# A layer's first keys rotated ahead of the last FFN pair's second residual addition, with a root of their own

## The chip, the cores and the metric

One core of one Trainium2 chip runs the whole program. It has five engines with a queue each: TensorE (PE in the profile, with its weight loads as PEld), VectorE (DVE), ScalarE (ACT), GpSimd (POOL) and SyncE (SP), which issues the DMAs. The time is that of one launch on the device, in microseconds (us); less is better.

## The reference

A transformer block with differential attention and a quantized linear layer, a second block with plain attention, and then a stack of six layers on 8 sequences of 512 rows of 128 channels. The change touches the stack alone:

```
def attn_layer(x, Wqkv, qs, ksc, Wo):
    q, k, v = jnp.split(x @ Wqkv, 3, -1)          # 16 heads of 64
    q = l2norm(q) * qs
    k = l2norm(k) * ksc
    q = q * cos * scale + rotate_half(q) * sin * scale
    k = k * cos / scale + rotate_half(k) * sin / scale
    out = local_attention(q, k, v)                # windows of 32, the one before included
    return out @ Wo

for i in range(DEPTH):                            # 6
    x = attn_layer(shift_tokens(x), ...) + x
    x = ffn_layer(shift_tokens(x), ...) + x
```

`l2norm` divides each head's row of 64 by its length, so each row of 128 positions needs 16 roots for the keys and 16 for the queries.

## The kernel before

The kernel is written engine by engine, with semaphores between the engines; the order of each engine's instructions is the order of the code. A layer has two parts. In the attention part 32 tiles of 128 rows (8 sequences of 4) pass through a pipeline three tiles deep: `tiles` calls `slot(front, mid, back, order)` for each, where `front` is the tile whose keys and queries are rotated, `mid` the one whose keys and queries are transposed, and `back` the one whose scores, softmax and output are made. The layer's first tile enters with `order` 1, the second with 2, all later ones with 3; 5 and 4 are the last two.

For a front tile the work goes around like this. PE multiplies the rows by the weights for K, V and Q into PSUM. ACT squares K and Q into the tile `ls_r`. DVE multiplies K and Q by the table of cosines (`ls_a`, L1802) and their halves by the table of sines (`ls_q`, L1807, two instructions), sums the squares to norms (`ls_ss`, L1812: 16 columns for K, 16 for Q), bounds them from below by a maximum (L1861) and makes a first guess of the inverse root on the bits (L1863). POOL adds cosines and sines of K (L1324), refines the roots of both in 13 small steps (L1336 to L1341, the first of which halves and negates the norms), scales K (L1344), adds Q (L1347) and scales Q (L1349). PE then transposes K (L1515) and Q (L1551), ACT copies both back to SBUF, and PE makes the scores (L1455). For a layer's first tile DVE itself refines the roots, in nine steps on 32 columns (L1879 to L1881), and POOL only waits for them.

The FFN part works on pairs of sequences: `layer(p, more)` for four pairs. At the end of a pair DVE adds the outputs to the stream, once for each sequence of the pair (L1914). In the last pair PE already multiplies the next layer's first rows: K between the outputs of the two sequences, Q behind them (L1407), into PSUM banks of their own (`K_EARLY`, `Q_EARLY`), and ACT squares K there (L1657). The V product of the first tile (L1544) waits until both residuals are added. The next layer's tables are ready by then (`s_tab`).

Of the kernel before, what the change touches and what calls it, by code (L numbers as in the profile page):

```python
# [11 lines left out]
ALU = mybir.AluOpType  # L12
ACT = mybir.ActivationFunctionType
AX = mybir.AxisListType

P = 128
# [6 lines left out]
H = 16  # L23
# [61 lines left out]
def program(nc, x, consts, wqkv0, wproj0, wff0, rows0, wqkv1, wo1, wqkv, wo, qkscale, w1, w2, cols, b2, out):  # L85
    with ExitStack() as outer:
# [111 lines left out]
        with ExitStack() as ctx:  # L198
# [54 lines left out]
            with ExitStack() as c2:  # L253
                def sem(name):
                    return scoped(both, "a0_" + name)
# [887 lines left out]
        with ExitStack() as ctx:  # L1143
# [40 lines left out]
            s_rdk, s_rdq, s_rs, s_nw = sem("k_norms"), sem("q_norms"), sem("rsqrt_first"), sem("rsqrt_steps")  # L1184
            s_fr = sem("rsqrt_steps_first_tile")
            s_ck, s_cq, s_nk, s_nq = sem("k_rotated"), sem("q_rotated"), sem("k_normal"), sem("q_normal")
# [7 lines left out]
            f_ch = sem("f_chain")  # L1194
            NP = 13
            NF = 8 + NRS
# [103 lines left out]
            def _(pool):  # L1300
# [7 lines left out]
                pool.memset(kT[:, :, 0:WIN], 0.0).then_inc(s_zero, 1)  # L1308
                pool.memset(nw[:, 0, :], -0.5).then_inc(s_zero, 1)
                pool.memset(nw[:, 1, :], 1.5).then_inc(s_zero, 1)  # L1310
                pool.wait_ge(s_zero, 7)
                v4 = lambda z: z[:, :].rearrange("p (a h e) -> p a h e", a=2, h=H)

                def whole(l, last):
                    def slot(front, mid, back, order):
                        if front:
                            b, t, n = front
                            n, q = l * TILES + n + 1, t % 2
                            y, h, u = rn[:, q, :], nw[:, 2, :], nw[:, 3, :]
                            scale = lambda a: rn[:, q, a * H:a * H + H].unsqueeze(2).to_broadcast([P, H, DH])  # L1320
                            a4, b4 = v4(A[q]), v4(SW)
                            pool.wait_ge(s_ak, n)
                            pool.wait_ge(s_bk, n)
                            pool.tensor_tensor(a4[:, 1], a4[:, 1], b4[:, 1], ALU.add).then_inc(s_ck, 1)  # L1324
                            step = [0]

                            def link(ins):
                                step[0] += 1
                                ins.then_inc(s_nw, 1)
                                pool.wait_ge(s_nw, (n - 1) * NP + step[0])  # L1330

                            if order == 1:
                                pool.wait_ge(s_nw, n * NP)
                            else:
                                pool.wait_ge(s_rs, 2 * n)
                                link(pool.tensor_tensor(h, ss[:, q, :], nw[:, 0, :], ALU.mult))  # L1336
                                for _ in range(3):
                                    link(pool.tensor_tensor(u, y, y, ALU.mult))
                                    link(pool.tensor_tensor(u, u, h, ALU.mult))
                                    link(pool.tensor_tensor(u, u, nw[:, 1, :], ALU.add))  # L1340
                                    link(pool.tensor_tensor(y, y, u, ALU.mult))  # L1341
                                assert step[0] == NP
                            pool.wait_ge(s_ck, n)
                            pool.tensor_tensor(a4[:, 1], a4[:, 1], scale(1), ALU.mult).then_inc(s_nk, 1)  # L1344
                            pool.wait_ge(s_aq, n)
                            pool.wait_ge(s_bq, n)
                            pool.tensor_tensor(a4[:, 0], a4[:, 0], b4[:, 0], ALU.add).then_inc(s_cq, 1)  # L1347
                            pool.wait_ge(s_cq, n)
                            pool.tensor_tensor(a4[:, 0], a4[:, 0], scale(0), ALU.mult).then_inc(s_nq, 1)  # L1349
# [393 lines left out]
            def _(dve):  # L1743
                for s in range(2):
                    dve.wait_ge(s_xl[s], PAIRS)
                    dve.wait_ge(f_xt[s], 1)
                dve.wait_ge(s_res, 1)

                def whole(l, last):
# [41 lines left out]
                    def slot(front, mid, back, order):  # L1791
# [7 lines left out]
                        def cosines(a, at, done):  # L1799
                            src = banks(at, 2).rearrange("p (h e) -> p h e", e=DH)  # L1800
                            tab = TC[:, ft, a, :].unsqueeze(1).to_broadcast([P, H, DH])
                            nc.vector.tensor_tensor(v4(A[fq])[:, a], src, tab, ALU.mult).then_inc(done, 1)  # L1802

                        def sines(a, at, done):
                            src = banks(at, 2).rearrange("p (h e) -> p h e", e=DH)
                            for lo, hi in ((0, h2), (h2, 0)):
                                ins = nc.vector.tensor_tensor(v4(SW)[:, a, :, lo:lo + h2], src[:, :, hi:hi + h2],  # L1807
                                                              TS[:, ft, a, lo:lo + h2].unsqueeze(1).to_broadcast([P, H, h2]), ALU.mult)
                            ins.then_inc(done, 1)

                        def norms(a, done):
                            nc.vector.tensor_reduce(ss[:, fq, a * H:a * H + H], v4(SQ)[:, a], AX.X, ALU.add).then_inc(done, 1)  # L1812

                        if back:
                            for a in range(2):
# [6 lines left out]
                                                        top.unsqueeze(2).to_broadcast([P, H // 2, 2 * WIN]), ALU.subtract).then_inc(s_sub, 1)  # L1822
                        if front:
                            dve.wait_ge(s_tab, l + 1)
                            dve.wait_ge(s_sqk, nf)
                            cosines(1, K_BANK if order > 1 else K_EARLY, s_ak)
                            if order > 1:
                                dve.wait_ge(s_ck, nf - 1)
                            sines(1, K_BANK if order > 1 else K_EARLY, s_bk)
                        def residual(b, t, n):  # L1830
# [23 lines left out]
                        if front:  # L1854
                            norms(1, s_rdk)
                            dve.wait_ge(s_sqq, nf)
                            norms(0, s_rdq)
                            dve.wait_ge(s_rdk, nf)
                            dve.wait_ge(s_rdq, nf)
                            norm = ss[:, fq, :]  # L1860
                            nc.vector.tensor_scalar(norm, norm, 1e-24, None, ALU.max).then_inc(s_rs, 1)  # L1861
                            dve.wait_ge(s_rs, 2 * nf - 1)
                            nc.vector.tensor_scalar(rn[:, fq, :].bitcast(I32), norm.bitcast(I32), -0.5, float(0x5F3759DF),  # L1863
                                                    ALU.mult, ALU.add).then_inc(s_rs, 1)
                            if order == 1:
                                dve.wait_ge(s_rs, 2 * nf)
                                y, u = rn[:, fq, :], rf[:, :]
                                done = [0]

                                def rlink(ins):  # L1870
                                    done[0] += 1
                                    if done[0] == 9:
                                        ins.then_inc(s_nw, NP)
                                    else:
                                        ins.then_inc(s_fr, 1)
                                        dve.wait_ge(s_fr, l * 8 + done[0])

                                for _ in range(3):
                                    rlink(nc.vector.tensor_tensor(u, y, y, ALU.mult))  # L1879
                                    rlink(nc.vector.scalar_tensor_tensor(out=u, in0=u, scalar=-0.5, in1=norm, op0=ALU.mult, op1=ALU.mult))  # L1880
                                    rlink(nc.vector.scalar_tensor_tensor(out=y, in0=u, scalar=1.5, in1=y, op0=ALU.add, op1=ALU.mult))  # L1881
                            if order > 1:
                                dve.wait_ge(s_cq, nf - 1)
                            sines(0, Q_BANK if order > 1 else Q_EARLY, s_bq)
                        if order == 5:
                            centred(0)
                        if back and order != 5:
                            residual(b, t, n)
                        if front:
                            cosines(0, Q_BANK if order > 1 else Q_EARLY, s_aq)  # L1890

                    tiles(dve, lambda: None, slot, lambda b: None, lambda b: None)
                    nc.vector.memset(mx[:, 0:1], 0.0).then_inc(free_attn, 1)
                    def layer(p, more):
# [14 lines left out]
                        for s in range(2):  # L1909
# [4 lines left out]
                            nc.vector.tensor_tensor(to, bank(s, 0).rearrange("p (t d) -> p t d", t=NT),  # L1914
                                                    R[s][:, T:2 * T].rearrange("p (t d) -> p t d", t=NT), ALU.add).then_inc(s_xl[s], 1)

                    if last:
# [44 lines left out]
```

## Time and profile before

| what | us |
|---|---|
| median of 3 runs | 4312.94 (4312.39 to 4323.16) |
| the profiled execution | 4308.45 |
| its span, first to last instruction | 4306.6 |
| PE busy | 4052.7 (94%) |
| DVE busy | 3353.2 (78%) |
| POOL busy | 2620.8 (61%) |
| ACT busy | 2358.7 (55%) |

The profiled execution is one execution with the profiler on; the times of the runs are taken without it. Busy times overlap, and an engine that is busy for 94% of the span on average may still stand for some microseconds at one place, again at each of the six layers.

### The profile page before, as it was taken

To read this page: it belongs to the slowest core of one execution; us is meant where nothing else is said; L and a number is where in the kernel's file an instruction comes from. 1 tells how busy PE (TensorE), PEld (TensorE's weight loads), DVE (VectorE), ACT (ScalarE), POOL (GpSimd) and SP (SyncE) were. 2 spreads that over 40 slices of the span, in tenths; PEclk is the share of its full clock that TensorE was granted. 3 is DMA by queue.
4 is the path that set the end of the run, shared out by engine and by line. 5 is a ranking of instruction groups with operands and counts; after the bars stand their busy time and mean duration, and the time that the engine had idled before them with its cause. 6 is when DMAs were issued, how large, how long until landed. Compare 5 with 4: busy or idle time off the path is not lost. (4 is left out here: it accounts for less than half of the span.)

```text
span 4306.6 us, 164017 instructions
## 1 busy us (share of the span) xinstructions
PE 4052.7 (94%) x68417; PEld 2645.7 (61%) x68417; DVE 3353.2 (78%) x5648; ACT 2358.7 (55%) x3366; POOL 2620.8 (61%) x3609
## 2 busy tenths in 40 slices
PE   4988999989999999999999999999999999999998
PEld 2554333357776577765776666767667676667665
DVE  7786888868787778886888777887778877777786
ACT  3654777745555455554555545555445555455553
POOL 5552111157875477773878737787457875477772
PEclk9998999999999999999999999999999999999999
DMA  2323111123332133321333213333123322133330
GB/s 76 86 80 79 53 53 59 51 63 78 78 83 66 50 78 80 82 65 47 80 83 78 75 32 87 81 77 78 51 64 83 77 78 72 39 76 81 80 77 21
DMA packets 216795, 298.57 MB, mean 69 GB/s; under 512 B 44241, under 2 KB 110801, under 8 KB 215377
## 3 DMA queue, kind: packets, MB, share of 16 engines
q1 hardware_dynamic: 216144, 288.46, 25.4%
q8 instruction: 583, 9.55, 0.9%
q14 instruction: 68, 0.55, 0.0%
HBM read 58.13 MB, written 14.68 MB: 17 GB/s over the span
## 5 line engine op out<-in xcount | busy, mean ns | idle before, releaser
L1657 ACT ACTIVATE ls_r<-PS 128x1024 f32<-128x1024 f32 x192 | 196.7, 1024 | 741.0 <-PE PS L1471 714.7
L1802 DVE TENSOR_TENSOR ls_a<-PS,TC 128x1024 f32<-128x1024 f32 x384 | 467.8, 1220 | 66.2 <-ACT ls_r L1657 63.6
L1812 DVE TENSOR_REDUCE ls_ss<-ls_r 128x16 f32<-128x1024 f32 x384 | 465.9, 1215 | 64.1 <-ACT ls_r L1690 64.1
L1324 POOL TENSOR_TENSOR ls_a<-ls_a,ls_q 128x1024 f32<-128x1024 f32 x192 | 453.8, 2364 | 97.0 <-DVE ls_q L1807 97.0
L1807 DVE TENSOR_TENSOR ls_q<-PS,TS 128x512 f32<-128x512 f32 x768 | 491.6, 682 | 0.0
L1347 POOL TENSOR_TENSOR ls_a<-ls_a,ls_q 128x1024 f32<-128x1024 f32 x192 | 457.0, 2380 | 2.6 <-DVE ls_a L1802 2.6
L1571 PE MATMUL PS<-WO,ls_r 128*128 128x128 f32 x3072 | 400.3, 284 | 0.5 <-ACT ls_r L1700 0.5
L1690 ACT ACTIVATE ls_r<-PS 128x1024 f32<-128x1024 f32 x186 | 190.9, 1026 | 375.6 <-PE PS L1538 375.6
L1344 POOL TENSOR_TENSOR ls_a<-ls_a,ls_rn 128x1024 f32<-128x1024 f32 x192 | 365.3, 1903 | 29.2 <-DVE ls_rn L1881 14.6
L1538 PE MATMUL PS<-WQ,ls_xsT 128*128 128x512 f32 x744 | 380.2, 635 | 0.0
L1571 PEld LDWEIGHTS PS<-WO,ls_r 128*128 128x128 f32 x3072 | 364.6, 195 | 18.2 <-ACT ls_r L1700 1.9
L1349 POOL TENSOR_TENSOR ls_a<-ls_a,ls_rn 128x1024 f32<-128x1024 f32 x192 | 365.6, 1904 | 15.0
L1471 PE MATMUL PS<-WQ,ls_xsT 128*128 128x512 f32 x744 | 367.3, 616 | 2.2 <-DVE XL L1833 1.4
L1481 PE MATMUL PS<-WQ,ls_xsT 128*128 128x512 f32 x744 | 349.6, 592 | 0.0
L1067 DVE TENSOR_REDUCE mxs<-PS 128x2 f32<-128x1024 f32 x256 | 306.0, 1221 | 46.4 <-PE PS L921 44.1
L1002 ACT ACTIVATE PT<-PS 128x512 f32<-128x512 f32 x512 | 282.0, 599 | 108.9 <-PE PS L930 102.7
L1531 PE MATMUL PS<-ls_vb,ls_q 64*32 64x65 f32 x24576 | 286.6, 226 | 34.1 <-issue 28.0
L1455 PE MATMUL PS<-ls_kT,ls_qT 64*32 64x64 f32 x24576 | 318.0, 225 | 0.0
L1819 DVE TENSOR_REDUCE ls_mx<-PS 128x8 f32<-128x512 f32 x384 | 263.4, 686 | 65.2 <-PE PS L1455 60.9
L1455 PEld LDWEIGHTS PS<-ls_kT,ls_qT 64*32 64x32 f32 x24576 | 280.3, 105 | 50.0 <-issue 43.4
L1848 DVE RECIPROCAL ls_rc<-PS 128x14 f32<-128x14 f32 x192 | 47.2, 246 | 335.5 <-PE PS L1531 335.5
L1531 PEld LDWEIGHTS PS<-ls_vb,ls_q 64*32 64x32 f32 x24576 | 259.7, 105 | 72.2 <-issue 71.9
(271 smaller groups left out, 8489.2 us busy)
## 6 DMA issues: line engine op xcount, KB each, us to landing
ls_vb<-ls_vt SPq DMA_DIRECT2D x1152, 130.0 KB
ls_vb<-ls_vt SPq DMA_DIRECT2D x672, 65.0 KB
QT<-scratch SPq DMA_DIRECT2D x576, 32.0 KB
KT<-scratch SPq DMA_DIRECT2D x576, 32.0 KB
scratch<-WQ SPq DMA_DIRECT2D x96, 128.0 KB, 1.9
ls_xs<-XL SPq DMA_DIRECT2D x42, 256.0 KB, 3.2
WQ<-wqkv SPq DMA_DIRECT2D x6, 1536.0 KB, 6.4
ls_vb<-ls_vz SPq DMA_DIRECT2D x96, 65.0 KB
```

Source lines behind the costliest of these rows:

```text
L1324: pool.tensor_tensor(a4[:, 1], a4[:, 1], b4[:, 1], ALU.add).then_inc(s_ck, 1)
L1344: pool.tensor_tensor(a4[:, 1], a4[:, 1], scale(1), ALU.mult).then_inc(s_nk, 1)
L1347: pool.tensor_tensor(a4[:, 0], a4[:, 0], b4[:, 0], ALU.add).then_inc(s_cq, 1)
L1349: pool.tensor_tensor(a4[:, 0], a4[:, 0], scale(0), ALU.mult).then_inc(s_nq, 1)
L1455: ins = pe.matmul(banks(S_BANK[a])[WIN * w:WIN * w + WIN, i * 2 * WIN:(i + 1) * 2 * WIN], qT[r, i, WIN * w:WIN * w + WIN], kT[r, i, k0:k0 ...
L1471: ins = pe.matmul(banks(K_BANK + c), rows, WQ[:, INNER + c * 512:INNER + c * 512 + 512], start=True, stop=True)
L1531: ins = pe.matmul(o[WIN * w:WIN * w + WIN, at:at + DH + 1], PRT[r, i * P + WIN * w:i * P + WIN * w + WIN], VB[q][r, w, i, :], start=True, ...
L1538: ins = pe.matmul(banks(Q_BANK + c), rows, WQ[:, c * 512:c * 512 + 512], start=True, stop=True)
L1571: ins = pe.matmul(banks(W_BANK)[:, 0:D], YT[:, i * P:i * P + P], WO[:, i, :], start=(i == 0), stop=(i == INNER // P - 1))
L1802: nc.vector.tensor_tensor(v4(A[fq])[:, a], src, tab, ALU.mult).then_inc(done, 1)
L1807: ins = nc.vector.tensor_tensor(v4(SW)[:, a, :, lo:lo + h2], src[:, :, hi:hi + h2], TS[:, ft, a, lo:lo + h2].unsqueeze(1).to_broadcast([P, ...
L1812: nc.vector.tensor_reduce(ss[:, fq, a * H:a * H + H], v4(SQ)[:, a], AX.X, ALU.add).then_inc(done, 1)
```

## The change

Four things are done:

1. DVE's cosines and sines of a layer's first K tile (`first_keys`) stand ahead of the second residual addition of the previous layer's last pair; for the first layer they stand ahead of the loop over layers, where they stood before in effect.
2. The first tile's root is split. K's norms, guess and nine steps (`first_roots`, 16 columns) come first, with a semaphore of their own (`s_kf`) that POOL's scaling of K waits for; then DVE rotates Q; then come Q's norms and Q's root, and POOL's scaling of Q waits for that.
3. In every tile the maximum on DVE also multiplies by -0.5, and the guess takes another constant for that.
4. So POOL's first small step falls away in every tile but the first of a layer: 12 steps (`NP`) instead of 13. They read the halved norms from `ls_ss`.

```diff
-            NP = 13
+            NP = 12
...
                             if order == 1:
-                                pool.wait_ge(s_nw, n * NP)
+                                pool.wait_ge(s_kf, l + 1)
                             else:
                                 pool.wait_ge(s_rs, 2 * n)
-                                link(pool.tensor_tensor(h, ss[:, q, :], nw[:, 0, :], ALU.mult))
...
                             pool.tensor_tensor(a4[:, 0], a4[:, 0], b4[:, 0], ALU.add).then_inc(s_cq, 1)
+                            if order == 1:
+                                pool.wait_ge(s_nw, n * NP)
                             pool.wait_ge(s_cq, n)
...
+                def halved(x):
+                    return nc.vector.tensor_scalar(x, x, 1e-24, -0.5, ALU.max, ALU.mult)
...
+                def first_keys(l):
+                    dve.wait_ge(s_tab, l + 1)
+                    dve.wait_ge(s_sqk, l * TILES + 1)
+                    cosines_of(0, 1, K_EARLY, s_ak)
+                    sines_of(0, 1, K_EARLY, s_bk)
+
+                def first_roots(l):
+                    nf = l * TILES + 1
+                    norms_of(0, 1, s_rdk)
+                    dve.wait_ge(s_rdk, nf)
+                    x, y, u = ss[:, 0, H:2 * H], rn[:, 0, H:2 * H], rf[:, H:2 * H]
+                    halved(x).then_inc(s_fr, 1)
+                    dve.wait_ge(s_fr, l * 18 + 1)
+                    guessed(y, x).then_inc(s_fr, 1)
+                    dve.wait_ge(s_fr, l * 18 + 2)
+                    refined(l, y, x, u, 2, s_kf, 1)
+
+                first_keys(0)
...
                         if front:
-                            norms(1, s_rdk)
-                            dve.wait_ge(s_sqq, nf)
+                            if order == 1:
+                                first_roots(l)
+                                dve.wait_ge(s_sqq, nf)
+                                sines(0, Q_EARLY, s_bq)
+                                cosines(0, Q_EARLY, s_aq)
+                            else:
+                                norms(1, s_rdk)
+                                dve.wait_ge(s_sqq, nf)
                             norms(0, s_rdq)
...
+                            if not more and not last and s == 0:
+                                first_keys(l + 1)
```

On DVE, at the end of a layer and the start of the next, the program had the two residuals (L1914), a memset, the loop's branch, and then the first tile's K cosines, K sines, norms and maximum:

```order
-L1914 TENSOR_TENSOR XL<-PS,ls_r 128x512 x2
-L1922 MEMSET ls_mx 128x1
-L1924 REGISTER_ALU
-L1924 COMPARE_AND_BRANCH
-L1802 TENSOR_TENSOR ls_a<-PS,TC 128x1024
-L1807 TENSOR_TENSOR ls_q<-PS,TS 128x16x32 x2
-L1812 TENSOR_REDUCE ls_ss<-ls_r 128x16 x2
-L1861 TENSOR_SCALAR ls_ss<-ls_ss 128x32
```

At the same place of the changed program (line numbers are those of the changed kernel: L1959 the residual, L1754 cosines, L1759 sines, L1764 norms, L1767 the maximum):

```order
+L1959 TENSOR_TENSOR XL<-PS,ls_r 128x512
+L1791 REGISTER_ALU
+L1792 ISA
+L1754 TENSOR_TENSOR ls_a<-PS,TC 128x1024
+L1759 TENSOR_TENSOR ls_q<-PS,TS 128x16x32 x2
+L1959 TENSOR_TENSOR XL<-PS,ls_r 128x512
+L1969 MEMSET ls_mx 128x1
+L1971 REGISTER_ALU
+L1971 COMPARE_AND_BRANCH
+L1764 TENSOR_REDUCE ls_ss<-ls_r 128x16
+L1767 TENSOR_SCALAR ls_ss<-ls_ss 128x16
+L1770 TENSOR_SCALAR ls_rn<-ls_ss 128x16
```

K's cosines and sines moved between the two residuals, and behind the branch stands K's root alone. Behind the ninth step of that root, also on DVE, come now the Q sines and cosines, Q's norms, and Q's own maximum, guess and steps:

```order
+L1782 SCALAR_TENSOR_TENSOR ls_rn<-ls_rf,ls_rn 128x16
+L1759 TENSOR_TENSOR ls_q<-PS,TS 128x16x32 x2
+L1754 TENSOR_TENSOR ls_a<-PS,TC 128x1024
+L1764 TENSOR_REDUCE ls_ss<-ls_r 128x16
+L1767 TENSOR_SCALAR ls_ss<-ls_ss 128x16
+L1770 TENSOR_SCALAR ls_rn<-ls_ss 128x16
```

Before, the one root's last step was followed by the Q sines and by two sets of cosines, Q's of the first tile and K's of the second; now eleven small instructions more stand between the Q cosines and the second tile.

## Rows read from the trace of the kernel before

**Rows 1.** PE's waits, whole run: line, releaser, us in total, times, longest.

```profile
PE PS L1515 <- DVE ls_a L1802: 18.6, 6, 3.5
...
PE PS L1551 <- POOL ls_a L1349: 8.6, 7, 1.7
```

**Rows 2.** Busy time (x instructions) in a stretch inside the first layer's attention.

```profile
core 0: us, PE busy (x) PEld busy (x) DVE busy (x) ACT busy (x) POOL busy (x), PEclk, DMA share, GB/s
940.00:1360.00 420.00, 414.52 (x9078) 295.09 (x9076) 338.02 (x540) 233.05 (x327) 333.60 (x479) 1.00 0.30 78
```

**Rows 3.** Time line of DVE at the second layer's start: start, duration, instruction, [idle before].

```profile
1453.07 0.69 DVE L1914 TENSOR_TENSOR XL<-PS,ls_r 128x512 f32<-128x512 f32 x1 [3.71 <-PE PS L1612]
...
1453.82 1.23 DVE L1802 TENSOR_TENSOR ls_a<-PS,TC 128x1024 f32<-128x1024 f32 x1
...
1456.15 2.33 DVE L1812 TENSOR_REDUCE ls_ss<-ls_r 128x16 f32<-128x1024 f32 x2
...
1458.59 0.18 DVE L1861 TENSOR_SCALAR ls_ss<-ls_ss 128x32 f32<-128x32 f32 x1
...
1460.91 0.19 DVE L1881 SCALAR_TENSOR_TENSOR ls_rn<-ls_rf,ls_rn 128x32 f32<-128x32 f32 x1
1461.02 1.28 DVE L1807 TENSOR_TENSOR ls_q<-PS,TS 128x512 f32<-128x512 f32 x2
...
1462.21 2.35 DVE L1802 TENSOR_TENSOR ls_a<-PS,TC 128x1024 f32<-128x1024 f32 x2
...
1470.72 1.28 DVE L1807 TENSOR_TENSOR ls_q<-PS,TS 128x512 f32<-128x512 f32 x2
```

**Rows 4.** Time line of POOL at the same place.

```profile
1456.38 2.36 POOL L1324 TENSOR_TENSOR ls_a<-ls_a,ls_q 128x1024 f32<-128x1024 f32 x1 [17.47 <-DVE ls_q L1807]
...
1461.18 1.91 POOL L1344 TENSOR_TENSOR ls_a<-ls_a,ls_rn 128x1024 f32<-128x1024 f32 x1 [2.44 <-DVE ls_rn L1881]
...
1465.95 1.90 POOL L1349 TENSOR_TENSOR ls_a<-ls_a,ls_rn 128x1024 f32<-128x1024 f32 x1
```

**Rows 5.** Time line of ACT and PE at the same place.

```profile
1450.33 1.02 ACT L1657 ACTIVATE ls_r<-PS 128x1024 f32<-128x1024 f32 x1 [4.48 <-PE PS L1407]
...
1455.06 1.98 PE L1544 MATMUL PS<-WQ,ls_xsT 128*128 128x512 f32 x4 [0.38 <-issue]
...
1463.53 1.84 PE L1515 MATMUL PS<-CT,ls_a 128*128 128x128 f32 x8 [3.06 <-DVE ls_a L1802]
...
1467.99 1.07 PE L1551 MATMUL PS<-CT,ls_a 128*128 128x128 f32 x8
...
1470.50 1.59 PE L1455 MATMUL PS<-ls_kT,ls_qT 64*32 64x64 f32 x128
```

**Rows 6.** Stretches as in rows 2, at two layers' starts; the granted clock is third from the end.

```profile
1464.00:1465.00 1.00, 1.00 (x7) 1.00 (x6) 1.00 (x2) 0.00 (x0) 1.00 (x1) 0.50 0.91 223
...
3163.95:3164.95 1.00, 0.55 (x3) 0.58 (x4) 1.00 (x2) 0.00 (x0) 0.57 (x1) 0.50 0.41 100
...
3168.95:3169.95 1.00, 1.00 (x3) 0.47 (x3) 0.00 (x0) 0.16 (x1) 1.00 (x1) 0.50 0.64 206
```

**Rows 7.** A small DVE instruction (ns min/median/max), and one beside POOL's adds.

```profile
L111 DVE TENSOR_SCALAR ls_fs<-ls_fs x24: 171/172/1200, 1368.9 to 4269.3; 128x8 int32<-128x8 int32 x24
...
4229.63 2.49 POOL L1370 TENSOR_TENSOR ls_r<-ls_r,X 128x512 f32<-128x512 f32 x2
...
4230.96 1.19 DVE L111 TENSOR_SCALAR ls_fs<-ls_fs 128x8 int32<-128x8 int32 x1
```

**Rows 8.** Time line of POOL at the first layer's start.

```profile
892.34 2.36 POOL L1324 TENSOR_TENSOR ls_a<-ls_a,ls_q 128x1024 f32<-128x1024 f32 x1 [9.78 <-DVE ls_q L1807]
```

**Rows 9.** Time line of POOL, PE and DVE at the first layer's end of attention.

```profile
1349.95 0.25 POOL L1336 TENSOR_TENSOR ls_nw<-ls_ss,ls_nw 128x32 f32<-128x32 f32 x1 [1.64 <-DVE ls_rn L1863]
1350.28 0.24 POOL L1338 TENSOR_TENSOR ls_nw<-ls_rn 128x32 f32<-128x32 f32 x1
...
1360.62 1.06 PE L1551 MATMUL PS<-CT,ls_a 128*128 128x128 f32 x8 [1.48 <-POOL ls_a L1349]
...
1364.58 0.69 DVE L1819 TENSOR_REDUCE ls_mx<-PS 128x8 f32<-128x512 f32 x1 [0.68 <-PE PS L1455]
```

More of the change, by code:

```diff
@@ L1184, in program @@
             s_rdk, s_rdq, s_rs, s_nw = sem("k_norms"), sem("q_norms"), sem("rsqrt_first"), sem("rsqrt_steps")
-            s_fr = sem("rsqrt_steps_first_tile")
+            s_fr, s_kf = sem("rsqrt_steps_first_tile"), sem("k_roots_first_tile")
             s_ck, s_cq, s_nk, s_nq = sem("k_rotated"), sem("q_rotated"), sem("k_normal"), sem("q_normal")
@@ L1308, in _ @@
                 pool.memset(kT[:, :, 0:WIN], 0.0).then_inc(s_zero, 1)
-                pool.memset(nw[:, 0, :], -0.5).then_inc(s_zero, 1)
                 pool.memset(nw[:, 1, :], 1.5).then_inc(s_zero, 1)
-                pool.wait_ge(s_zero, 7)
+                pool.wait_ge(s_zero, 6)
                 v4 = lambda z: z[:, :].rearrange("p (a h e) -> p a h e", a=2, h=H)
@@ L1318, in slot @@
                             n, q = l * TILES + n + 1, t % 2
-                            y, h, u = rn[:, q, :], nw[:, 2, :], nw[:, 3, :]
+                            y, h, u = rn[:, q, :], ss[:, q, :], nw[:, 3, :]
                             scale = lambda a: rn[:, q, a * H:a * H + H].unsqueeze(2).to_broadcast([P, H, DH])
@@ L1747, in _, with cosines_of, sines_of @@
                 dve.wait_ge(s_res, 1)
+                v4 = lambda z: z[:, :].rearrange("p (a h e) -> p a h e", a=2, h=H)
+                h2 = DH // 2
+                def cosines_of(ft, a, at, done):
+                    src = banks(at, 2).rearrange("p (h e) -> p h e", e=DH)
+                    tab = TC[:, ft, a, :].unsqueeze(1).to_broadcast([P, H, DH])
+                    nc.vector.tensor_tensor(v4(A[ft % 2])[:, a], src, tab, ALU.mult).then_inc(done, 1)
+                def sines_of(ft, a, at, done):
+                    src = banks(at, 2).rearrange("p (h e) -> p h e", e=DH)
+                    for lo, hi in ((0, h2), (h2, 0)):
+                        ins = nc.vector.tensor_tensor(v4(SW)[:, a, :, lo:lo + h2], src[:, :, hi:hi + h2],
+                                                      TS[:, ft, a, lo:lo + h2].unsqueeze(1).to_broadcast([P, H, h2]), ALU.mult)
+                    ins.then_inc(done, 1)
@@ new lines, in norms_of, with guessed @@
+                def norms_of(fq, a, done):
+                    nc.vector.tensor_reduce(ss[:, fq, a * H:a * H + H], v4(SQ)[:, a], AX.X, ALU.add).then_inc(done, 1)
+                def halved(x):
+                    return nc.vector.tensor_scalar(x, x, 1e-24, -0.5, ALU.max, ALU.mult)
+                def guessed(y, x):
+                    return nc.vector.tensor_scalar(y.bitcast(I32), x.bitcast(I32), -0.5, float(0x5F3759DF - 2 ** 30 - 2 ** 22),
+                                                   ALU.mult, ALU.add)
@@ new lines, in refined @@
+                def refined(l, y, x, u, before, sem_, count):
+                    ops = []
+                    for i in range(3):
+                        for j in range(3):
+                            if j == 0:
+                                ins = nc.vector.tensor_tensor(u, y, y, ALU.mult)
+                            elif j == 1:
+                                ins = nc.vector.tensor_tensor(u, u, x, ALU.mult)
+                            else:
+                                ins = nc.vector.scalar_tensor_tensor(out=y, in0=u, scalar=1.5, in1=y, op0=ALU.add, op1=ALU.mult)
+                            if (i, j) == (2, 2):
+                                ins.then_inc(sem_, count)
+                            else:
+                                ins.then_inc(s_fr, 1)
+                                before += 1
+                                dve.wait_ge(s_fr, l * 18 + before)
@@ L1799, in cosines @@
                         def cosines(a, at, done):
-                            src = banks(at, 2).rearrange("p (h e) -> p h e", e=DH)
-                            tab = TC[:, ft, a, :].unsqueeze(1).to_broadcast([P, H, DH])
-                            nc.vector.tensor_tensor(v4(A[fq])[:, a], src, tab, ALU.mult).then_inc(done, 1)
+                            cosines_of(ft, a, at, done)
                         def sines(a, at, done):
[L1805 to L1809, printed above, removed]
+                            sines_of(ft, a, at, done)
                         def norms(a, done):
-                            nc.vector.tensor_reduce(ss[:, fq, a * H:a * H + H], v4(SQ)[:, a], AX.X, ALU.add).then_inc(done, 1)
+                            norms_of(fq, a, done)
                         if back:
@@ L1822, in slot @@
                                                         top.unsqueeze(2).to_broadcast([P, H // 2, 2 * WIN]), ALU.subtract).then_inc(s_sub, 1)
-                        if front:
+                        if front and order > 1:
                             dve.wait_ge(s_tab, l + 1)
                             dve.wait_ge(s_sqk, nf)
[L1826 to L1829, printed above, removed]
+                            cosines(1, K_BANK, s_ak)
+                            dve.wait_ge(s_ck, nf - 1)
+                            sines(1, K_BANK, s_bk)
                         def residual(b, t, n):
@@ L1854, in slot @@
                         if front:
-                            norms(1, s_rdk)
-                            dve.wait_ge(s_sqq, nf)
+                            if order == 1:
[3 more added lines that the diff above has]
+                                cosines(0, Q_EARLY, s_aq)
+                            else:
+                                norms(1, s_rdk)
+                                dve.wait_ge(s_sqq, nf)
                             norms(0, s_rdq)
@@ L1859, in slot @@
                             dve.wait_ge(s_rdq, nf)
-                            norm = ss[:, fq, :]
-                            nc.vector.tensor_scalar(norm, norm, 1e-24, None, ALU.max).then_inc(s_rs, 1)
+                            cols_ = slice(0, 2 * H if order > 1 else H)
+                            x, y = ss[:, fq, cols_], rn[:, fq, cols_]
+                            halved(x).then_inc(s_rs, 1)
                             dve.wait_ge(s_rs, 2 * nf - 1)
-                            nc.vector.tensor_scalar(rn[:, fq, :].bitcast(I32), norm.bitcast(I32), -0.5, float(0x5F3759DF),
-                                                    ALU.mult, ALU.add).then_inc(s_rs, 1)
+                            guessed(y, x).then_inc(s_rs, 1)
                             if order == 1:
                                 dve.wait_ge(s_rs, 2 * nf)
[L1867 to L1881, printed above, removed]
+                                refined(l, y, x, rf[:, 0:H], 10, s_nw, NP)
                             if order > 1:
                                 dve.wait_ge(s_cq, nf - 1)
-                            sines(0, Q_BANK if order > 1 else Q_EARLY, s_bq)
+                                sines(0, Q_BANK, s_bq)
                         if order == 5:
@@ L1888, in slot @@
                             residual(b, t, n)
-                        if front:
-                            cosines(0, Q_BANK if order > 1 else Q_EARLY, s_aq)
+                        if front and order > 1:
+                            cosines(0, Q_BANK, s_aq)
                     tiles(dve, lambda: None, slot, lambda b: None, lambda b: None)
```

## The prediction, made before the changed kernel was run

> **What bounds the kernel now.** I read the waits of the engines first, then the time line of the place where one layer ends and the next begins, engine by engine. Inside a layer's attention TensorE (PE) sets the pace: it is busy for 414.52 of 420 us in the middle of a layer, against 338.02 for VectorE (DVE) and 333.60 for GpSimd (POOL) [rows 2]; POOL's chain of small steps even waits 1.64 us for DVE before it starts [rows 9]. What the change touches is therefore worth something only where PE stands still: 18.6 us in six waits for the first tile's K transposes (L1515), one at each of the six layers' starts, and 8.6 us in seven waits for Q transposes behind POOL's last scaling (L1551) [rows 1]; that last wait stands at a layer's end [rows 9].
>
> The start of the second layer is read in [rows 3 to 5]; I call the tile in work "first" and the one behind it "second". ACT's squares of K end at 1450.33 + 1.02 = 1451.35, but DVE takes the K cosines up only at 1453.82, since the second residual, which stands ahead of them, waits for PE until 1453.07. POOL adds at 1456.38, then waits for the root of both norms until 1461.18; PE waits 3.06 us and gets the K transposes at 1463.53, the Q transposes at 1467.99 and the scores at 1470.50. DVE begins the second tile's Q sines at 1470.72. The reader should see that these are one chain that PE can't overtake: DVE, POOL, PE, ACT, and DVE again.
>
> **K ahead of the second residual.** The K cosines can start at 1451.38, 2.44 us earlier, so POOL's first add starts at 1453.94 instead of 1456.38. This holds for five layers; in the first layer nothing is there to be passed, and its add stays where it is, at 892.34 [rows 8]. The second residual is pushed back: K cosines and sines keep DVE for 1456.15 - 1453.82 = 2.33, so it starts at 1453.71 instead of 1453.07 and ends at 1454.40. Behind it waits PE's V product, which begins at 1455.06 [rows 5], so I cost the delay at nothing; if that cover were gone it would be 0.64. DVE's memset for the FFN weights' DMAs moves by the same 0.64 and is needed a layer later.
>
> **The two roots.** Before, one root for 32 columns: from the norms' maximum at 1458.59 to the last step at 1460.91, 2.32 us, eleven instructions [rows 3]. After, two roots of eleven instructions each with 16 columns. No row shows 16 columns; a last step of 32 columns takes 0.19 [rows 3] and an instruction of 8 columns 0.17 [rows 7], so the saving lies between nothing and 11 x 0.02 = 0.22. I take 0.2 (16 columns stand nearer to 8): 2.12 per root.
>
> **The price that the diff doesn't show.** Each root begins with a DVE instruction of one SBUF input and a constant (the maximum times -0.5). Such an instruction of 8 columns takes 0.17 at the median and 1.20 at the most [rows 7]; the row of 1.19 began at 4230.96 and ended at 4232.15, 0.03 after POOL's two adds, which ran from 4229.63 for 2.49 us. So it was held until POOL had finished. Before, the maximum at 1458.59 came when POOL's add (1456.38 + 2.36 = 1458.74) was as good as over. After the change both roots start while POOL is in a 2.36-us add: K's root beside K's add, Q's root beside Q's add. The Trainium skill, page "SBUF — State Buffer", section "Who interferes with whom", speaks against the change in the same way: VectorE and GpSimd share a pair of SBUF ports, whoever starts first keeps it for the whole instruction, and a tensor_scalar that reads and writes SBUF can take it. By that rule the sum is the -1.4 below, by the unheld median it would be the first rival's -9.9.
>
> With a for the start of POOL's first K add: K norms end and the maximum stands ready before a + 2.36, is held to a + 2.39, and so counts as if begun at a + 2.21. Last step a + 4.33; Q sines a + 4.44 (0.11 behind the last step, as 1460.91 to 1461.02); POOL's K scaling a + 4.60 (0.27 behind, as 1460.91 to 1461.18; before a + 4.80), 1.91 long. Q cosines a + 5.63 (1.19 behind the sines), ending a + 6.86; PE's K transposes a + 6.95 (before a + 7.15), POOL's Q add a + 6.93 to 9.29. Q norms, 1.15 behind the cosines, end at a + 7.99 and the maximum could go at a + 8.1: it is held to a + 9.32 and counts from 9.14. Last step a + 11.26, POOL's Q scaling a + 11.53 (before a + 9.57). Now the second tile: K cosines a + 11.37, sines, K norms 2.33 later at a + 13.70, Q norms 1.12 behind them without a wait (ACT's squares for them follow the Q product, which PE reaches 3 us earlier), maximum, guess, Q sines at a + 16.46 (2.33 for the two norms, 0.11, 0.31 for maximum and guess). Before it was 1470.72 - 1456.38 = 14.34. So this stretch is 2.1 us **longer** than before (1.9 to 2.5 with the bounds of the narrower steps), and five layers begin it 2.44 **earlier**: 0.3 us earlier there, 2.1 later in the first layer.
>
> **One POOL step fewer in 186 tiles.** A step is 1350.28 - 1349.95 = 0.33 us [rows 9]. Inside a layer POOL has that time to spare, worth nothing. At a layer's end PE waits 1.48 us for the scaling behind this chain, ACT, the scores and DVE's maxima follow at once (DVE idle 0.68 for PE), and the layer's FFN begins behind them: 0.33 for each of six layers, 2.0 us.
>
> **PE's clock.** PE's gap moves: K transposes at 1453.94 + 6.95 = 1460.9 nearly join the work before them (it ended at 1463.53 - 3.06 = 1460.47), the Q product follows them until about 1463.8 (an estimate: four matmuls as in the V product, 1.98 [rows 5]), and Q transposes come at a + 13.5 = 1467.5. That is a gap of 3.7 us. Behind the 3.06 of before the granted clock stood at 0.50, that is 1.2 GHz [rows 6], and was back when the Q transposes took 1.07 at 1467.99. A like stretch now would cover the Q transposes (0.8 more, as L1515's 1.84 against 1.07) and leave the scores at 1470.0 to 1470.8, done by 1472.4 (1.59 long); DVE comes out of its Q cosines only at a + 17.65 + 1.23 = 1472.8. Hidden, so I take nothing; if the scores themselves ran at half, they would end at 1474.0 and cost 1.2 per start.
>
> **Sum.** 5 x (-0.3) + 2.1 - 2.0 = -1.4 us. The profiled execution took 4308.45 (span 4306.6), which gives 4307.0; the median of the three runs, 4312.94, stands 4.5 above it, and the same difference gives 4311.5. No change of under 0.3% (12.9 us) can be told from none here.
>
> **Rivals.** *The hold doesn't bite* (POOL's add of this shape lets the root through). Then the two roots begin 0.38 and 1.04 earlier, 1.42 in all: -1.7 at five starts, +0.7 in the first layer, -2.0 at the ends, -9.9 together: 4303.0. For it speaks that no row shows POOL's 1024-column add holding a 16-column instruction; against it the row that was held to within 0.03. Chance 0.12. *PE's clock decides, and the kernel is slower.* The place is the scores of the first tile behind the new gap. At the fifth layer's start the clock was at 0.50 from 3163.95 to 3169.95 [rows 6], 6.0 us. With 1.2 lost at six starts the sum is +5.8 (4318.7); with stretches of 6.0 us, half of each lost but for 0.4 of slack, 2.6 at each start, +14.2 (4327.1). It decides from 2.4 us at every start ((12.9 + 1.4) / 6). Against it: at the second layer's start the stretch was over within 4.5 us (1463.53 to 1467.99). Chance 0.13, 0.05 of it beyond 0.3%. The forecast keeps 0.75.
>
> **Range.** From the first rival's 4303 to the second's milder form, rounded up for the spread of the runs: 4303 to 4320. Faster by over 0.3% would need more than the first rival gives: 0.04. Slower by over 0.3%: 0.06. Within: 0.90.
>
> **What would show it.** Right: at the starts of layers two to six the K cosines stand ahead of the second residual; the first instruction of each root is several times its 0.18 and ends with POOL's add; PE's wait at L1515 shrinks from 3.06 to under 1 and a longer one appears ahead of the Q transposes; the first layer's second tile is about 2 us later; PE's wait at each layer's end is 0.33 shorter. Wrong: unheld roots of 2.1 us (faster), or scores at a clock of 0.50 (slower), or PE's V product waiting for the second residual.

## The result and the profile after

The changed kernel takes 4322.98 us (median of 12 runs, 4317.18 to 4326.23) against 4313.04 for the kernel before (12 runs, 4307.78 to 4323.16): ratio 1.002, 95% interval 1.0011 to 1.0029. It is slower by 0.2%. The forecast was 4311.5, with a range of 4303 to 4320.

The profiled execution of the changed kernel took 4321.74. The head of its page (span; then busy time, share and instructions of each engine):

```profile
span 4319.9 us, 163790 instructions
PE 4056.6 (94%) x68417; PEld 2648.9 (61%) x68417; DVE 3374.6 (78%) x5714; ACT 2358.9 (55%) x3366; POOL 2573.7 (60%) x3422
```

The span is 13.3 us longer (the medians differ by 9.9: the profiled execution before lay 4.6 below its median, this one 1.2), and the busy times hardly tell where. PE's waits in the whole run (line, releaser, us in total, times, longest), which answer to [rows 1]:

```profile
PE PS L1551 <- POOL ls_a L1349: 29.0, 12, 3.9
...
PE PS L1515 <- DVE ls_a L1754: 5.2, 2, 2.8
```

The wait for the first K transposes has all but gone (5.2 us in two waits, 18.6 in six before), and a longer one has come for the Q transposes: 29.0 in twelve, of which six stand at layers' starts. The time line of VectorE at the second layer's start, to be held against [rows 3] (start, duration, instruction, [idle before]):

```profile
1457.97 1.23 DVE L1754 TENSOR_TENSOR ls_a<-PS,TC 128x1024 f32<-128x1024 f32 x1 [2.01 <-ACT ls_r L1657]
1459.11 1.28 DVE L1759 TENSOR_TENSOR ls_q<-PS,TS 128x512 f32<-128x512 f32 x2
1460.30 0.68 DVE L1959 TENSOR_TENSOR XL<-PS,ls_r 128x512 f32<-128x512 f32 x1
...
1462.16 0.75 DVE L1767 TENSOR_SCALAR ls_ss<-ls_ss 128x16 f32<-128x16 f32 x1
1462.95 0.18 DVE L1770 TENSOR_SCALAR ls_rn<-ls_ss 128x16 int32<-128x16 int32 x1
...
1468.57 1.24 DVE L1767 TENSOR_SCALAR ls_ss<-ls_ss 128x16 f32<-128x16 f32 x1
1469.84 0.17 DVE L1770 TENSOR_SCALAR ls_rn<-ls_ss 128x16 int32<-128x16 int32 x1
...
1472.10 1.23 DVE L1754 TENSOR_TENSOR ls_a<-PS,TC 128x1024 f32<-128x1024 f32 x1
...
1479.70 0.69 DVE L1873 TENSOR_REDUCE ls_mx<-PS 128x8 f32<-128x512 f32 x1
...
1484.35 1.23 DVE L1754 TENSOR_TENSOR ls_a<-PS,TC 128x1024 f32<-128x1024 f32 x1 [1.90 <-ACT ls_r L1657]
```

K's cosines stand ahead of the second residual. Both roots open with an instruction that takes 0.75 and 1.24 where the next one of the same size takes 0.18. The last line is the third tile's K cosines, which wait 1.90 us for ACT's squares; before they waited for nothing (1475.70 in the rows further down). POOL at the same place:

```profile
1460.53 2.35 POOL L1323 TENSOR_TENSOR ls_a<-ls_a,ls_q 128x1024 f32<-128x1024 f32 x1 [15.05 <-DVE ls_q L1759]
1465.08 1.90 POOL L1342 TENSOR_TENSOR ls_a<-ls_a,ls_rn 128x1024 f32<-128x1024 f32 x1 [2.20 <-DVE ls_rn L1782]
1467.41 2.36 POOL L1345 TENSOR_TENSOR ls_a<-ls_a,ls_q 128x1024 f32<-128x1024 f32 x1 [0.43 <-DVE ls_a L1754]
1472.04 1.90 POOL L1349 TENSOR_TENSOR ls_a<-ls_a,ls_rn 128x1024 f32<-128x1024 f32 x1 [2.27 <-DVE ls_rn L1782]
```

The adds end at 1462.88 and 1469.77; the two held instructions end at 1462.91 and 1469.81. Now PE, against [rows 5]:

```profile
1467.44 1.06 PE L1515 MATMUL PS<-CT,ls_a 128*128 128x128 f32 x8 [0.38 <-issue]
1468.34 1.88 PE L1538 MATMUL PS<-WQ,ls_xsT 128*128 128x512 f32 x4
1474.09 1.94 PE L1551 MATMUL PS<-CT,ls_a 128*128 128x128 f32 x8 [3.87 <-POOL ls_a L1349]
1477.15 0.61 PE L1448 MATMUL PS<-winb,selb 64*128 64x512 bf16 x2 [1.12 <-ACT ls_qT L1693]
1477.69 2.06 PE L1455 MATMUL PS<-ls_kT,ls_qT 64*32 64x64 f32 x128
1479.67 3.58 PE L1471 MATMUL PS<-WQ,ls_xsT 128*128 128x512 f32 x4
1483.09 1.88 PE L1481 MATMUL PS<-WQ,ls_xsT 128*128 128x512 f32 x4
```

The K transposes take 1.06 where they took 1.84; but behind the gap of 3.87 the Q transposes take 1.94 (1.07 before), the scores 2.06 (1.59) and the third tile's K product (L1471) 3.58, where it took 1.96 before. ACT squares the third tile's keys only when that product is done:

```profile
1483.29 1.02 ACT L1657 ACTIVATE ls_r<-PS 128x1024 f32<-128x1024 f32 x1 [6.20 <-PE PS L1471]
```

The same product and the third tile's K cosines in the kernel before:

```profile
1472.45 1.96 PE L1471 MATMUL PS<-WQ,ls_xsT 128*128 128x512 f32 x4 [0.36 <-issue]
1475.70 1.21 DVE L1802 TENSOR_TENSOR ls_a<-PS,TC 128x1024 f32<-128x1024 f32 x1
```

The granted clock (third figure from the end) in stretches of 1 us of the changed kernel tells why:

```profile
1470.00:1471.00 1.00, 0.22 (x1) 0.00 (x0) 0.83 (x6) 0.74 (x1) 0.00 (x0) 1.00 0.60 133
1474.00:1475.00 1.00, 0.91 (x5) 0.94 (x6) 1.00 (x2) 0.00 (x0) 0.33 (x1) 0.50 0.72 181
...
1481.00:1482.00 1.00, 1.00 (x2) 0.36 (x2) 0.97 (x3) 0.00 (x0) 0.92 (x2) 0.50 0.00 0
1483.00:1484.00 1.00, 1.00 (x4) 0.43 (x3) 0.00 (x0) 0.71 (x1) 1.00 (x2) 1.00 0.00 0
```

From about 1472.7 to 1482.9 the clock stands at 0.50, that is 1.2 GHz: it falls inside the gap and is back some 10 us later. It is so at five of the six starts; at the fifth layer's it is back after about 7. Before it was about 3.4 us at five starts and 6.8 at the fifth layer's. Added up over 45 stretches of 1 us from each of the six starts, what the clock fell short of 1.00 makes about 12 us before and about 29 after.

Where the 13.3 us lie, added up over the six layers, after minus before, counted from each layer's first K add:

| stretch | us |
|---|---|
| first K add to the first tile's score maximum | +13.7 |
| from there to the third tile's K cosines | +11.2 |
| from there to the last tile's Q scaling | -0.8 |
| last Q scaling to the next layer's first K add, five times | -9.0 |
| ahead of the stack and behind it | -1.8 |

The first two rows repeat from start to start. The others are of one execution each and known less well: ahead of the stack, where the change does nothing, the kept executions differ by up to 3.6 us from the one before, and the third row of the kernels below lies between -4.2 and +10.5.

### The profile page after: what moved, and what is told of

It reads as the page before. It is cut to its first block and busy times, and to the rows that moved or that the text cites. A ratio compares the mean times of both kernels' runs of the same rounds, so it can differ in the third digit from the quotient of the medians.

```text
span 4319.9 us, 163790 instructions
## 1 busy us (share of the span) xinstructions
PE 4056.6 (94%) x68417; PEld 2648.9 (61%) x68417; DVE 3374.6 (78%) x5714; ACT 2358.9 (55%) x3366; POOL 2573.7 (60%) x3422
## 5 line engine op out<-in xcount | busy, mean ns | idle before, releaser
L1657 ACT ACTIVATE ls_r<-PS 128x1024 f32<-128x1024 f32 x192 | 196.7, 1024 | 750.0 <-PE PS L1471 723.6
L1754 DVE TENSOR_TENSOR ls_a<-PS,TC 128x1024 f32<-128x1024 f32 x384 | 468.0, 1219 | 85.4 <-ACT ls_r L1657 80.5
L1764 DVE TENSOR_REDUCE ls_ss<-ls_r 128x16 f32<-128x1024 f32 x384 | 465.8, 1214 | 50.6 <-ACT ls_r L1690 50.6
L1759 DVE TENSOR_TENSOR ls_q<-PS,TS 128x512 f32<-128x512 f32 x768 | 491.4, 681 | 0.0
L1336 POOL TENSOR_TENSOR ls_nw<-ls_rn 128x32 f32<-128x32 f32 x558 | 134.1, 240 | 478.6 <-DVE ls_rn L1770 449.5
L1471 PE MATMUL PS<-WQ,ls_xsT 128*128 128x512 f32 x744 | 375.6, 628 | 0.7
```

The lines of the kernel that those rows point to most:

```text
L1471: ins = pe.matmul(banks(K_BANK + c), rows, WQ[:, INNER + c * 512:INNER + c * 512 + 512], start=True, stop=True)
L1754: nc.vector.tensor_tensor(v4(A[ft % 2])[:, a], src, tab, ALU.mult).then_inc(done, 1)
```

## The experiments

**One root again.** The changed kernel with K still ahead of the residual, but one 32-column root behind both norms and the Q rotation behind it, as before.

```diff
-                            if order == 1:
-                                first_roots(l)
-                                dve.wait_ge(s_sqq, nf)
-                                sines(0, Q_EARLY, s_bq)
-                                cosines(0, Q_EARLY, s_aq)
-                            else:
-                                norms(1, s_rdk)
-                                dve.wait_ge(s_sqq, nf)
+                            norms(1, s_rdk)
+                            dve.wait_ge(s_sqq, nf)
                             norms(0, s_rdq)
...
-                                refined(l, y, x, rf[:, 0:H], 10, s_nw, NP)
+                                refined(l, y, x, rf[:, :], 0, s_nw, NP)
+                                sines(0, Q_EARLY, s_bq)
+                                cosines(0, Q_EARLY, s_aq)
```

> The changed kernel with one root of 32 columns again behind both norms, ahead of the Q rotation, and POOL's K scaling waiting for it; K's cosines and sines stay ahead of the second residual and POOL keeps 12 steps. Theory (the split does the harm: each root's first instruction is held by POOL's add, and PE's clock falls in the longer gap): the root starts behind POOL's first add, its first instruction takes 0.18 us, PE's wait for the K transposes falls from 3.06 to about 1.5, the starts of five layers come 1.5 us earlier and six layer ends 0.33: 9 us faster than before, ratio 0.998. Rival (K ahead of the residual does the harm, since the V product waits for the later second residual): not faster than before, 1.000 to 1.002.

Measured: 4301.19 (8 runs), ratio to before 0.997, interval 0.9959 to 0.998. It beats both kernels. Its second layer's start, VectorE and then PE (line numbers are two less than in the changed kernel):

```profile
1458.76 0.18 DVE L1765 TENSOR_SCALAR ls_ss<-ls_ss 128x32 f32<-128x32 f32 x1
...
1468.89 1.47 DVE L1765 TENSOR_SCALAR ls_ss<-ls_ss 128x32 f32<-128x32 f32 x1
```

```profile
1463.69 1.06 PE L1513 MATMUL PS<-CT,ls_a 128*128 128x128 f32 x8 [1.40 <-DVE ls_a L1752]
...
1468.16 1.06 PE L1549 MATMUL PS<-CT,ls_a 128*128 128x128 f32 x8 [1.69 <-POOL ls_a L1347]
1470.34 0.39 PE L1446 MATMUL PS<-winb,selb 64*128 64x512 bf16 x2 [1.12 <-ACT ls_qT L1691]
1470.66 1.48 PE L1453 MATMUL PS<-ls_kT,ls_qT 64*32 64x64 f32 x128
```

```profile
1467.00:1477.00 10.00, 6.96 (x150) 4.13 (x150) 8.87 (x12) 3.62 (x5) 8.73 (x16) 1.00 0.50 123
```

PE's standstill falls into two gaps of 1.40 and 1.69 instead of one of 3.87; at this start and three others the clock stays at 1.00, and what falls short of it at all six makes 3.4 us. The first root isn't held, since POOL's add is over by then; the second tile's maximum is (1.47).

**Constant and twelve steps alone.** The kernel before with parts 3 and 4 of the change only; K is rotated behind the residual, and there is one root.

```diff
-            NP = 13
+            NP = 12
...
-                            nc.vector.tensor_scalar(norm, norm, 1e-24, None, ALU.max).then_inc(s_rs, 1)
+                            halved(x).then_inc(s_rs, 1)
```

> The kernel before with the factor -0.5 in DVE's maximum and 12 steps on POOL instead of 13, nothing else: K is rotated behind the second residual, one root. Theory: 0.33 us at each of six layers' ends, 2 us faster, ratio 0.9995, and nothing inside the layers. Rival (the slower time comes from the 186 tiles inside the layers, as POOL now reads the norms that DVE writes in place): 8 to 10 us slower, 1.002.

Measured: 4311.36 (12 runs), ratio 0.9995, interval 0.9986 to 1.0003. A gain of 2 us is inside that interval, and so is none; a loss that could explain +9.9 is not. The trace shows it at the place where it was expected: PE's wait at the first layer's end, 1.48 before [rows 9], is 0.93, shorter by 0.55 where one step is 0.33:

```profile
1360.59 1.06 PE L1549 MATMUL PS<-CT,ls_a 128*128 128x128 f32 x8 [0.93 <-POOL ls_a L1347]
```

**The gap filled.** The changed kernel, but PE makes the Q product of each layer's second tile three times over, into the same banks, so that the same wait for POOL finds it at work.

```diff
-                                for c in range(2):
+                                for c in (0, 1) * (3 if order == 2 else 1):
```

> The changed kernel with PE's Q product of each layer's second tile made three times over (the same values, eight matmuls more, 3.8 us of PE work in the gap ahead of the first Q transposes). Theory (the clock is about half of the loss): the granted clock stays at 1.00 from the K transposes to the fourth product, the third tile comes 1.5 to 2 us earlier at each start, 9 to 12 us faster than the changed kernel, about level with the kernel before, ratio 0.999 to 1.000. Rival (the hold alone makes the loss, the half-speed work is hidden): the clock is back and the time stays at 1.002.

Measured: 4314.42 (11 runs), ratio 1.0, interval 0.9991 to 1.0009. More work for PE, and less time than the changed kernel: 0.2%, some 8.6 us, with intervals that don't overlap. PE and one stretch of the clock:

```profile
1464.73 1.06 PE L1515 MATMUL PS<-CT,ls_a 128*128 128x128 f32 x8 [0.39 <-POOL ls_a L1342]
1465.64 5.32 PE L1538 MATMUL PS<-WQ,ls_xsT 128*128 128x512 f32 x12
1471.41 1.06 PE L1551 MATMUL PS<-CT,ls_a 128*128 128x128 f32 x8 [0.45 <-POOL ls_a L1349]
...
1475.54 1.98 PE L1471 MATMUL PS<-WQ,ls_xsT 128*128 128x512 f32 x4
```

```profile
1474.00:1475.00 1.00, 1.00 (x103) 1.00 (x107) 0.86 (x4) 0.00 (x0) 0.59 (x3) 1.00 0.05 8
```

The Q transposes still wait for POOL and come at the same distance from the K add (13.58 us, against 13.56). But the clock is at 1.00 (at five of the six starts), the third tile's K product takes 1.98, and its cosines follow on VectorE without a wait:

```profile
1479.48 1.22 DVE L1754 TENSOR_TENSOR ls_a<-PS,TC 128x1024 f32<-128x1024 f32 x1
```

That is 21.65 us behind the K add (1457.83), against 23.82 in the changed kernel and 19.32 before. The third tile's cosines are late by 24.9 us over the six starts in the changed kernel, and by 13.5 in this one: so the clock is 11.4 of it and the longer chain of VectorE and POOL 13.5.

**K back behind the residual.** The changed kernel without part 1: `first_keys(l)` is called at the first slot of the layer.

```diff
-                first_keys(0)
...
+                        if front and order == 1:
+                            first_keys(l)
...
-                            if not more and not last and s == 0:
-                                first_keys(l + 1)
```

> The changed kernel with K's cosines and sines of a layer's first tile behind the second residual again, as before; the two roots, the Q rotation between them and POOL's 12 steps stay. Theory (K ahead of the residual is worth 2.4 us at five starts): 12 us slower than the changed kernel, about 20 to 22 us slower than before, ratio 1.005. Rival (K ahead of the residual does the harm): faster than the changed kernel, at most 1.001.

Measured: 4331.83 (5 runs), ratio 1.0041, interval 1.0029 to 1.0054: 9 us slower than the changed kernel, where 12 were expected. K ahead of the residual is a gain. PE's waits of this kernel show two gaps at each start instead of one:

```profile
PE PS L1551 <- POOL ls_a L1349: 18.2, 12, 2.5
PE PS L1515 <- DVE ls_a L1754: 18.1, 6, 4.1
```

The second layer's start, PE and one stretch of the clock:

```profile
1468.99 1.67 PE L1515 MATMUL PS<-CT,ls_a 128*128 128x128 f32 x8 [2.42 <-DVE ls_a L1754]
...
1475.64 1.51 PE L1551 MATMUL PS<-CT,ls_a 128*128 128x128 f32 x8 [2.18 <-POOL ls_a L1349]
...
1477.00:1482.00 5.00, 3.88 (x133) 2.62 (x133) 4.82 (x9) 1.02 (x1) 3.88 (x12) 0.50 0.21 57
```

Two gaps of 2.42 and 2.18 are no better for the clock than one of 3.87: it stands at 0.50 twice, for about 3.4 and 6.8 us, and falls short of 1.00 by about 31 us over the six starts (29 in the changed kernel).

**Adds out of the roots' way.** The changed kernel, with POOL's two first-tile adds behind its waits for the roots.

```diff
+                            if order == 1:
+                                pool.wait_ge(s_kf, l + 1)
                             pool.tensor_tensor(a4[:, 1], a4[:, 1], b4[:, 1], ALU.add).then_inc(s_ck, 1)
...
+                            if order == 1:
+                                pool.wait_ge(s_nw, n * NP)
                             pool.tensor_tensor(a4[:, 0], a4[:, 0], b4[:, 0], ALU.add).then_inc(s_cq, 1)
```

> The changed kernel, with GpSimd's first-tile add of the keys (L1323) put behind its wait for the keys' root, and its add of the queries behind its wait for the queries' root; nothing else moves. Theory (VectorE's first root instruction is held by the GpSimd add that runs beside it): with no add beside them both opening tensor_scalars of 128x16 take about 0.18 us at all six starts (0.75 to 1.38 and 1.24 in the changed kernel). The keys' add of 2.36 us then follows the root instead of running beside it, while the root ends 0.5 to 1.2 us earlier, so the keys' scaling begins 1 to 2 us later, the gap of TensorE ahead of the queries' transposes is no shorter than the 3.9 us of the changed kernel, and the half clock stays. The time is that of the changed kernel or up to 15 us more: ratio to before 1.002 to 1.006. Rival (the operation on 16 columns is slow by itself, or held by a transfer or by ScalarE): the two instructions stay over 0.7 us with no add running beside them.

Measured: 4331.25 (7 runs) against 4317.74 for the kernel before beside it (12 runs), ratio 1.0029, interval 1.0017 to 1.004. VectorE, then POOL, at the second layer's start:

```profile
1463.24 0.17 DVE L1767 TENSOR_SCALAR ls_ss<-ls_ss 128x16 f32<-128x16 f32 x1
...
1469.07 0.89 DVE L1767 TENSOR_SCALAR ls_ss<-ls_ss 128x16 f32<-128x16 f32 x1
```

```profile
1465.59 2.37 POOL L1325 TENSOR_TENSOR ls_a<-ls_a,ls_q 128x1024 f32<-128x1024 f32 x1 [19.02 <-DVE ls_rn L1782]
1468.03 1.90 POOL L1342 TENSOR_TENSOR ls_a<-ls_a,ls_rn 128x1024 f32<-128x1024 f32 x1
```

K's root opens in 0.17 with no add beside it, at all six starts: the hold by POOL is shown, and the rival (the operation slow by itself) has fallen. The theory's 0.18 for Q's root missed: it took 0.89, since POOL's scaling of K had moved beside it; it ended at 1469.96, the scaling at 1469.93. The second tile's maximum, not held in the changed kernel, now is: it takes 1.58 to 2.07 at the six starts, beside POOL's K add. As expected the keys' scaling comes later: 8.98 us behind the K cosines, against 7.11. So the hold isn't won by moving the add.

**The second tile's add moved as well.** The one-root kernel, with POOL's K add of each layer's second tile behind its wait for the guess.

```diff
+                            if order == 2:
+                                pool.wait_ge(s_rs, 2 * n)
                             pool.tensor_tensor(a4[:, 1], a4[:, 1], b4[:, 1], ALU.add).then_inc(s_ck, 1)
```

> The kernel with one root of 32 columns behind both norms (keys still rotated ahead of the residual, queries rotated behind the root), in which GpSimd's add of the second tile's keys alone is put behind its wait for that tile's first guess, so that VectorE's maximum is not held there (1.47 us for an operation of 0.18). Theory that the hold is what is still lost there: VectorE wins 1.3 us ahead of the second tile's queries, GpSimd's chain for the second tile begins about 1 us later since its add runs after the guess and not beside it; a gain of 0 to 1 us per layer start, so 0 to 6 us on 4301, ratio to before 0.996 to 0.9975. Rival: GpSimd's chain of that tile (add, 12 steps, scaling) is what ends last, and the later add costs 1 us per start: 6 us more than the one-root kernel, ratio 0.998 to 0.999.

Measured: 4305.24 (6 runs) against 4317.74 beside it, ratio 0.997, interval 0.9958 to 0.9983, the same ratio as the one-root kernel. The maximum isn't held any more:

```profile
1474.12 0.18 DVE L1767 TENSOR_SCALAR ls_ss<-ls_ss 128x32 f32<-128x32 f32 x1
```

But the third tile's K cosines come 20.42 us behind the K add and wait 0.98 for ACT; without this edit it was 20.43 and 0.40. What VectorE wins, it waits for ACT's squares instead. A gain or loss of up to about 5 us stays inside the interval.

## Why the prediction was wrong

**The step that failed is PE's clock**, "Hidden, so I take nothing". The gap was forecast rightly (3.7 us; 3.87 measured), and so was the half clock behind it. Two things were missed. I took the length of the half-clock stretch from the second layer's start before, over within 4.5 us [rows 5], though another start showed 6.0 us [rows 6]; it became about 10 at five starts. And I asked only whether the first tile's scores would be late for VectorE. They were, but by little, 0.1 us at four starts and 0.3 at the sixth layer's: in the second layer VectorE comes out of its cosines at 1479.60, and its maximum begins at 1479.70. The work that had no cover is the one behind: the third tile's K product, 3.58 instead of 1.96, then ACT's squares, then VectorE's K cosines. VectorE waits there 11.4 us in all at the six starts of the changed kernel, 0.6 before and 0.4 with the gap filled. The filled gap agrees with the size: it gives back 8.6 us of time (about 3 to 14 by the two intervals, an estimate) and 11.4 by the marks. This is the rival "PE's clock decides", at a price between its two forms (4318.7 and 4327.1), but at the third tile's keys, not at the first tile's scores as that rival had it. The prediction also took 0.3% as the least that can be told from none; with twelve runs of each kernel 0.2% is told.

**K ahead of the residual** was right as a mechanism: forecast 2.44 earlier at five starts, -12.2. Counted from the first residual, the K cosines come 2.43 us earlier at four starts and 2.30 at the sixth layer's. Four layer ends became shorter by 2.2 to 3.4 us, 10.7 together, POOL's shorter chain included. The fifth became 1.7 longer, and two things stand there that were not forecast. PE ran at half clock for some 10 us in that layer's FFN, against some 3.4 before:

```profile
3655.00:3660.00 5.00, 5.00 (x25) 4.76 (x24) 0.00 (x0) 2.48 (x3) 0.00 (x0) 0.50 0.00 0
```

And POOL's first K add of the sixth layer began 2.5 us behind the sines (3735.93), where 0.14 is usual, and waited for nothing that the profile names:

```profile
3738.44 2.36 POOL L1323 TENSOR_TENSOR ls_a<-ls_a,ls_q 128x1024 f32<-128x1024 f32 x1 [17.42 <-issue]
```

The sixth layer stands outside the loop in the program, and packets of an instruction queue moved within a microsecond or two of this place; the filled kernel and the one with split roots and K behind the residual wait there too, the kernel before and the others show no such wait. That POOL waited for its code is a guess from this and wasn't tried. What the FFN's clock costs there isn't shown either. The residual's delay stayed hidden, as forecast: in the second layer the V product begins 0.38 behind the product ahead of it, as in [rows 5].

**The hold** was right in place and size: held to 0.03 and 0.04 us behind POOL's adds (1462.91 against 1462.88, 1469.81 against 1469.77), K's at the first five starts and Q's at all six. The Trainium skill's page "SBUF — State Buffer", section "Who interferes with whom", was cited for it, and the trace agrees; the kernel with its adds moved shows that the scaling holds in the same way.

**The two roots and the stretch** were forecast at +2.12 per start and came out a little longer. By the forecast's own marks: POOL's Q scaling a + 11.51 (forecast 11.53), the second tile's K cosines a + 11.57 (11.37), its Q sines a + 16.66 (16.46): +2.3 instead of +2.1. To the third tile's cosines, with the clock out of it, it is 13.5 over six starts where 12.7 was forecast.

**One POOL step fewer** was right: PE's waits for it at the six layers' ends make 6.15 us, against 8.27, 2.1 less where 2.0 was forecast. In the time alone it can't be told apart from nothing.

So K's -12.2 and five of the six POOL steps (-1.7) came out as -9.0 together, the stretch's +12.7 as +13.5, and the clock's nothing as +11.4: by far the largest part of the 14.7 us between the forecast's -1.4 and the +13.3 of the traces.

## What to carry to other kernels

Moving a standstill of PE and lengthening it by less than a microsecond (3.06 to 3.87 us here) isn't neutral: look at the granted clock behind the gap, and follow each instruction that would run at half of it to the engine that waits for its result, past the first one. Two shorter gaps instead of one kept the clock up where they were 1.40 and 1.69 us, and not where they were 2.42 and 2.18. A split that releases one half of a chain earlier puts its small instructions beside other engines' long ones; here the undivided root, with K still taken ahead, was the faster kernel (4301.19).

## What the runs showed of the hardware that was not expected

- The gap of PE ahead of the Q transposes at each start of the changed kernel, 3.63 to 3.88 us, came with 7 to 10 us at half clock, which set in inside the gap (in the second layer about 1472.7 to 1482.9, PE being busy again from 1474.09). The gaps before, 2.92 to 3.48 us, came with about 3.4 us (6.8 at the fifth layer's start). Gaps of 2.42 and 2.18 came with 3.4 and 6.8 us, gaps of 1.40 and 1.69 with none (each pair at the second layer's start).
- With the same product of four matmuls made three times, twice of it for nothing, the run ended sooner than with it made once: 5.32 us of work in a gap kept the clock at 1.00 and saved 8.6 us.
- A VectorE tensor_scalar of 16 or 32 columns, 0.17 to 0.18 us alone, lasted 0.75 to 2.07 us beside POOL's add or scaling of 1024 columns. In all 50 such cases at the layers' starts of the kept traces it ended 0.03 to 0.04 us behind POOL's instruction.
